# FP4 quantiser of an eight-core layered kernel: rounding by exponent bits in place of threshold comparisons

### Which function is being tuned?

```python
_GRID = jnp.array([0.0, 0.5, 1.0, 1.5, 2.0, 3.0, 4.0, 6.0])
_MID = jnp.array([0.25, 0.75, 1.25, 1.75, 2.5, 3.5, 5.0])

def fp4_quant_dequant(x):
    xb = x.reshape(shape[:-1] + (shape[-1] // 16, 16))
    scale = jnp.max(jnp.abs(xb), axis=-1, keepdims=True) / 6.0
    scale = jnp.maximum(scale, 1e-12)
    xn = xb / scale
    idx = jnp.searchsorted(_MID, jnp.abs(xn))
    q = _GRID[idx] * jnp.sign(xn) * scale
    return q.reshape(shape)

def fp4_linear(x, w):
    return jnp.einsum('bsk,nk->bsn', fp4_quant_dequant(x), fp4_quant_dequant(w))

gate, y = fp4_linear(x, w_gate), fp4_linear(x, w_up)
h = jax.nn.silu(gate) * y
return fp4_linear(h, w_down)
```

### Which lines change?

The quantiser normalises a block as before, by a reciprocal that is now first multiplied by 1 - 2^-22. The signed quotient is then rounded in four VectorE operations: the exponent bits are masked out (an integer operation), the power of two is held at 1 or more and multiplied by 1.5 * 2^22, and that number is added to the quotient and taken off again. Sign and Abs on ScalarE and the nine comparisons and sums on VectorE go. Scaling keeps four steps, the third with two operations; rounding has four steps in place of nine. In the wide attention there are thus 16 steps in place of 26. Buffers of a slot: two wide ones in place of four. The scaled quotient is now waited for on VectorE itself.

```diff
--- before.py
+++ after.py
@@ -1350,8 +1350,8 @@
         self.most, self.sl = most, []
         for i in range(slots):
             self.sl.append({n: k.sb(ctx, f"{name}_{n}{i}", [P, most // (QB if n in ("top", "scale", "inv") else 1)])
-                            for n in ("a", "sign", "t", "q", "top", "scale", "inv")})
-        self.S = {n: k.sem(k.ctx, f"{name}_{n}") for n in ("own", "a", "signed", "q", "done")}
+                            for n in ("a", "lift", "top", "scale", "inv")})
+        self.S = {n: k.sem(k.ctx, f"{name}_{n}") for n in ("own", "q", "done")}
 
     def views(self, j, x):
 
@@ -1366,12 +1366,13 @@
 
         return b, nb, blocks, wide
 
-    SCALE, ROUND = range(0, 4), range(4, 13)
+    SCALE, ROUND = range(0, 4), range(4, 8)
+    EXPONENT, DOWN, HALVES = 0x7F800000, 1.0 - 2.0 ** -22, 1.5 * 2.0 ** 22
 
     def vector_step(self, dve, own, n, j, x):
 
         b, nb, blocks, wide = self.views(j, x)
-        t, q, a, sign = (b[name][:, 0:x.shape[1]] for name in ("t", "q", "a", "sign"))
+        a, lift = (b[name][:, 0:x.shape[1]] for name in ("a", "lift"))
         if n == 0:
             if j >= len(self.sl):
                 dve.wait_ge(self.S["done"], j + 1 - len(self.sl))
@@ -1380,35 +1381,23 @@
             own.link(dve.tensor_scalar(b["scale"][:, 0:nb], b["top"][:, 0:nb], 1.0 / 6.0, 1e-12, ALU.mult, ALU.max))
         elif n == 2:
             own.link(dve.reciprocal(b["inv"][:, 0:nb], b["scale"][:, 0:nb]))
+            own.link(dve.tensor_scalar(b["inv"][:, 0:nb], b["inv"][:, 0:nb], self.DOWN, None, ALU.mult))
         elif n == 3:
-            dve.tensor_tensor(blocks(a), blocks(x), wide(b["inv"]), ALU.mult).then_inc(self.S["a"], 1)
+            own.link(dve.tensor_tensor(blocks(a), blocks(x), wide(b["inv"]), ALU.mult))
         elif n == 4:
-            dve.wait_ge(self.S["signed"], 2 * j + 2)
-            own.did(dve.tensor_scalar(a, t, 1.75, None, ALU.is_gt))
+            own.link(dve.tensor_scalar(lift.bitcast(mybir.dt.int32), a.bitcast(mybir.dt.int32), self.EXPONENT, None, ALU.bitwise_and))
         elif n == 5:
-            own.link(dve.tensor_scalar(q, t, 5.0, 2.0, ALU.is_gt, ALU.mult))
-        elif n in (6, 7):
-            own.link(dve.scalar_tensor_tensor(q, t, (3.5, 2.5)[n - 6], q, op0=ALU.is_gt, op1=ALU.add))
-        elif n == 8:
-            own.link(dve.scalar_tensor_tensor(q, q, 2.0, a, op0=ALU.mult, op1=ALU.add))
-        elif n in (9, 10, 11):
-            own.link(dve.scalar_tensor_tensor(q, t, (1.25, 0.75, 0.25)[n - 9], q, op0=ALU.is_gt, op1=ALU.add))
+            own.link(dve.tensor_scalar(lift, lift, 1.0, self.HALVES, ALU.max, ALU.mult))
+        elif n == 6:
+            own.link(dve.tensor_tensor(a, a, lift, ALU.add))
         else:
-            dve.scalar_tensor_tensor(q, q, 0.5, sign, op0=ALU.mult, op1=ALU.mult).then_inc(self.S["q"], 1)
-
-    def scalar_sign(self, act, j, x):
-
-        b, nb, blocks, wide = self.views(j, x)
-        F = x.shape[1]
-        act.wait_ge(self.S["a"], j + 1)
-        act.activation(b["sign"][:, 0:F], b["a"][:, 0:F], ACT.Sign).then_inc(self.S["signed"], 1)
-        act.activation(b["t"][:, 0:F], b["a"][:, 0:F], ACT.Abs).then_inc(self.S["signed"], 1)
+            dve.tensor_tensor(a, a, lift, ALU.subtract).then_inc(self.S["q"], 1)
 
     def pool_rescale(self, pool, j, x):
 
         b, nb, blocks, wide = self.views(j, x)
         pool.wait_ge(self.S["q"], j + 1)
-        pool.tensor_tensor(blocks(x), blocks(b["q"][:, 0:x.shape[1]]), wide(b["scale"]), ALU.mult).then_inc(self.S["done"], 1)
+        pool.tensor_tensor(blocks(x), blocks(b["a"][:, 0:x.shape[1]]), wide(b["scale"]), ALU.mult).then_inc(self.S["done"], 1)
 
 
 class WideWeights:
@@ -1458,7 +1447,6 @@
     AHEAD = 2
     HALVES = 2
     QUANTISE = {PAIRS * PER // ffn.SLICES * g + 4 * n + 6: (g, n) for g in range(ffn.SLICES) for n in (*Quantiser.SCALE, *Quantiser.ROUND)}
-    SIGN = {PAIRS * PER // ffn.SLICES * g + 4 * Quantiser.SCALE[-1] + 8: g for g in range(ffn.SLICES)}
     plan = {0: ("queries", 0), 2: ("queries", 1), 4: ("keys", 0), 6: ("keys", 1), 8: ("values", 0), 10: ("values", 1)}
 
     def unit(u):
@@ -1747,8 +1735,6 @@
                         exponent(u)
                         if u - 1 in tasks:
                             keep(u - 1)
-                        if u in SIGN:
-                            ffn.qz.scalar_sign(act, SIGN[u], ffn.slice(SIGN[u]))
                     keep_turned(U - 1)
                     act.wait_ge(S["made"], len(tasks) + 1)
                     keep_shares(GROUPS - 1).then_inc(S["kept"], 1)
@@ -2322,7 +2308,6 @@
                         act.wait_ge(S["h"], i - 1)
                     act.activation(a[:, i % 2, :], k.bank[:, i % 2, 0:FFI], ACT.Silu).then_inc(S["silu"], 1)
                 for j in range(MT // GROUP):
-                    qz.scalar_sign(act, j, hs[j])
                     if j < NT:
                         for pair in range(PAIRS):
                             at = ot[:, pair, tok(j)]
```

### Where does the old version spend its time?

The page is one execution under the profiler, slowest core; times in us unless marked ns, Lnnn a source line. Parts: engine busy times, 40 slices in busy tenths (PEclk is TensorE's granted clock), DMA queues, the critical chain, the costliest instruction groups (busy, mean ns, idle before and its releaser), DMA issues. The chain is left out here.

```text
span 1776.0 us, 31598 instructions; the slowest of 8 cores (1761.2 to 1776.0 us)
## 1 busy us (share of the span) xinstructions
PE 1516.0 (85%) x12514; PEld 867.3 (49%) x12514; DVE 1056.2 (59%) x1568; ACT 791.4 (45%) x1391; POOL 235.6 (13%) x218
## 2 busy tenths in 40 slices
PE   7999899489999999997687878779788787788785
PEld 3444499445555555554332632643463363265364
DVE  4824566355666566665757637727655764775664
ACT  4324455145655556554333324324344343444343
POOL 0002012300000000000104204202201211310310
PEclk9989999689999999999778989889899899899888
DMA  7001154120000000004013104102201301310300
GB/s 226 1 21 42 27 170 125 29 62 12 11 18 13 17 11 7 13 1 121 0 24 84 38 22 98 38 13 69 62 14 42 89 2 32 74 38 26 82 19 16
DMA packets 44382, 80.28 MB, mean 45 GB/s; under 512 B 9216, under 2 KB 28432, under 8 KB 42832
## 3 DMA queue, kind: packets, MB, share of 16 engines
q1 hardware_dynamic: 41872, 69.96, 14.4%
q0 software_dynamic: 2368, 8.29, 1.7%
HBM read 48.34 MB, written 5.24 MB: 30 GB/s over the span
## 5 line engine op out<-in xcount | busy, mean ns | idle before, releaser
L1667 DVE TENSOR_REDUCE l2a_top<-banks 128x1 f32<-128x1024 f32 x128 | 156.7, 1225 | 160.7 <-PE banks L1593 148.3
L1603 PEld LDWEIGHTS banks<-ident,l2a_p 128*128 128x128 f32 x1024 | 109.7, 141 | 100.0 <-ACT l2a_p L1723 69.7
L1723 ACT ACTIVATE l2a_p<-banks,l2a_top 128x1024 f32<-128x1024 f32 x128 | 142.7, 1115 | 15.4 <-DVE l2a_top L1667 4.5
L1593 PE MATMUL banks<-l2a_k,l2a_q 64*128 64x512 f32 x512 | 145.9, 648 | 2.0 <-PEq L1525 2.0
L1714 ACT COPY l2a_pt<-banks 128x512 f32<-128x512 f32 x128 | 75.0, 586 | 161.8 <-PE banks L1603 161.8
L1603 PE MATMUL banks<-ident,l2a_p 128*128 128x128 f32 x1024 | 139.9, 280 | 2.5 <-ACT l2a_p L1723 2.5
L1617 PE MATMUL banks<-l2a_pt,l2a_v 128*64 128x256 f32 x1024 | 137.4, 390 | 0.0
L2583 PE MATMUL banks<-l3f_sh,l3f_wq 128*128 128x512 f32 (+4 forms) x192 | 95.8, 583 | 25.9 <-issue 16.7
L2572 PE MATMUL banks<-l3f_sq,l3f_heads 128*16 128x512 f32 (+4 forms) x192 | 85.7, 530 | 9.5 <-ACT l3f_sq L2553 9.5
L1676 DVE COPY l2a_pt<-banks 128x512 f32<-128x512 f32 x128 | 87.1, 680 | 3.4 <-PE banks L1603 3.4
L1617 PEld LDWEIGHTS banks<-l2a_pt,l2a_v 128*64 128x64 f32 x1024 | 63.6, 136 | 51.9 <-issue 25.3
(11 more groups left out here) (431 smaller groups left out, 2909.5 us busy)
## 6 DMA issues: line engine op xcount, KB each, us to landing
l3f_rot<-l3f_straight SPq DMA_DIRECT2D x64, 128.0 KB, 2.3
l3f_wq<-in_l3f_wqk SPq DMA_DIRECT2D x7, 1024.0 KB, 5.8
moe_ew<-in_moe_experts SPq DMA_DIRECT2D x16, 386.0 KB, 5.6
l3f_rot<-l3f_straight SPq DMA_DIRECT2D x48, 104.0 KB, 2.2
l3f_rot<-l3f_straight SPq DMA_DIRECT2D x48, 96.0 KB, 2.2
l2a_q<-l2a_q SPq DMA_DIRECT2D x32, 128.0 KB, 2.3
l3f_wv<-in_l3f_wv SPq DMA_DIRECT2D x7, 512.0 KB, 6.1
l3f_wo<-in_l3f_wo SPq DMA_DIRECT2D x7, 512.0 KB, 3.7
```

The lines of the kernel that those rows point to most:

```text
L1593: ins = pe.matmul(k.bank[:, 2 * (u % 2) + c, :], b.q[r, h ^ c, P * qi:P * qi + P], b.k[r, h, :], start=True, stop=True)
L1603: ins = pe.transpose(k.bank[:, 4 + half, P * c:P * c + P], p[:, u % 2, at:at + P], k.ident[:, :])
L1667: dve.tensor_reduce(top[:, u % 4:u % 4 + 1], two(2 * (u % 2)), AX.X, ALU.max, negate=True).then_inc(S["top"], 1)
L1723: act.activation(p[:, u % 2, :], two(2 * (u % 2)), ACT.Exp, bias=top[:, u % 4:u % 4 + 1], accum_out=total[:, m % 2, i:i + 1]).then_inc(S[" ...
```

### What were the times without the change?

| | us |
|---|---|
| time, median of three runs (1780.53 to 1795.61) | 1780.79 |
| span of the profiled execution, slowest core (core 5; all cores 1761.2 to 1776.0) | 1776.0 |
| PE (TensorE) busy | 1516.0, 85% |
| DVE (VectorE) busy | 1056.2, 59% |
| ACT (ScalarE) busy | 791.4, 45% |
| POOL (GpSimd) busy | 235.6, 13% |
| granted TensorE clock, median of die 0 and of die 1 | 0.922 and 0.928 |

### What was expected?

VectorE's chain was taken to set the fp4 stage's end, TensorE to limit the wide attention. The chain's 16.7 us plus 0.8 for the attention, with clock and mask offsetting, made 17.5 us: 1763.3 us, range 1757 to 1769.

### Faster or slower?

Run time went down by 0.78%.

| | us |
|---|---|
| time after, median of five runs | 1767.5 |
| time before, median of five runs | 1782.91 |
| ratio after to before | 0.9922, 95% interval 0.9899 to 0.9946 |
| span of the profiled execution after, slowest core (core 1; all cores 1734.8 to 1765.7) | 1765.7 |

The change makes the kernel faster by 0.78%, 13.9 us of 1782.91 (interval 9.6 to 18.0). The forecast was 17.5 us.

A forecast was written before the change was run, and what follows sets the result against it.

The forecast's parts named there:

- The size of the chain: VectorE in the fp4 stage: cheaper roundings of the four blocks of h, less dearer scalings, save 16.7 us net.
- The attention: Wide attention, where TensorE is always busy: fewer VectorE and ScalarE operations save 0 to 1.5 us, entered as 0.8.
- TensorE's clock in the tail: End of the fp4 stage: shorter pauses may give TensorE a higher clock, worth perhaps 2 us, offset by the integer mask.
- an integer mask at half the rate: VectorE's rounding of h: a mask at the 892 ns rate would take back 1.5 us.
- The projections of the attention's output: TensorE in the fp4 stage: projections begin about five microseconds sooner and end near 854, before the third and fourth blocks.
- The line of 1%: Whole kernel: faster by over 1%, below 1763.0 us, had chance 0.48; within 1% had 0.50.
- The feared loss of clock in later stages: Stages behind fp4: TensorE's granted clock falls and takes back the gain and more, 1784 us; slower by over 1% had 0.02.

### Why was the prediction right about the chain and wrong by its additions?

**Main cause.** The kernel became faster because VectorE's chain of four scalings and four roundings in the fp4 stage became 16.6 us shorter, and this chain sets when the last block of h is ready. From the first reduction of h to the last rescaling it took 43.8 us before and 27.2 after, on every core. The new rounding in h alone gave a ratio of 0.9916 (0.9873 to 0.9958) to before, against 0.9922 for the whole change; in the attention alone it gave 1.0013 (0.9985 to 1.0041). Rounding every block of h twice put 7.4 us back into the chain, and the last product of the stage started 7.3 us later; the ratio rose to 0.9936 (0.9900 to 0.9972), which points the same way but is not clear of noise.

**The size of the chain: right.** The forecast was 16.7 us: roundings of 7.65 us cut to about 2.95, less 0.33 for each scaling's added multiply. A rounding took 2.94 us. The mask on int32 took 0.53 us, like the float tensor_scalar behind it, and the add and subtract 0.89 each. The Trainium skill, page "VectorE: DVE Perf Modes", section "The perf-mode tier table (the rule you actually need)", gives tensor_scalar on fp32 in SBUF twice the rate of tensor_tensor. By that rule, the trace agrees: from 704 to 1072 columns the tensor_scalar grew by 0.18 us (0.53 to 0.71) and the add by 0.38 (0.89 to 1.27), and about 0.2 us of each does not grow with the columns.

**The attention: right that it gives little, wrong to count 0.8 us.** The forecast added 0.8 us for fewer VectorE and ScalarE steps there. It gave 0: 433.2 us from first to last row maximum before and after. TensorE was busy for all of a 64 us window, and VectorE's wait for its scores grew from 160.7 to 170.7 us: work off the limiting engine had turned into waiting. One thing stays open. From the last row maximum to the first reduction of h it takes 24.2 or 25.9 us in the traces of every kernel, and 25.9 stands on 8 of 16 cores with the old rounding in the attention and on 5 of 32 with the new; no run was made to tell whether that is the change.

**TensorE's clock in the tail: the step that failed.** The forecast said that with shorter pauses TensorE might get a higher clock at the end of the stage, worth perhaps 2 us, set 1.5 us against it for an integer mask at half the rate, and so put the two at nothing. The mask cost nothing extra. The clock gave nothing. The projections of the attention's output did start five microseconds earlier and end before the last blocks, as forecast, and TensorE's pause ahead of the last transposes fell from 7.31 to 3.38 us. Yet the granted clock was 0.52 over the 9 us behind the pause, near the lower of the two levels (1.2 GHz), and before it was 0.58 over the 8 us there; the last transposes took 1.54 us as before, and the last product 5.49 us against 4.50. From the last rescaling to the combine the slowest core took 10.0 us, 1.0 more. That this 1.0 comes of the change is not shown: over the eight cores it is 8.8 to 10.0 us in both kernels, and it was 9.9 or 10.0 on seven cores with the new rounding in the attention alone. The length of the pause alone does not explain 4.50 against 5.49 either, since the longer pause stands before the shorter product; what decides between them stays open.

What removes the low clock is shown by a run. With the full change but ScalarE's two passes over each block of h (Sign and Abs) put back, unread by anyone, the projections ran to 858.25, next to the transposes, and TensorE went on almost without a pause. The last product then took 2.84 or 2.85 us on all eight cores, at a clock of 1.00 on the slowest, and the way from the last rescaling to the combine 7.1 to 8.4 us. That this makes the whole kernel faster is not shown: its ratio of 0.9902 (0.9869 to 0.9935) does not stand clear of 0.9916, and from the combine to the end its slowest core took 891.1 us against 887.2. What the run does show is that ScalarE's relief was no needed part of the gain. The Trainium skill, page "TensorE: Matmul & The Clock Gate", section "What's actually happening", says that TensorE's resting state is the throttled one and that activity lifts it; by that rule the trace agrees, 0.58 and 0.52 behind the pauses of before and after, and 1.00 without one.

**The sum.** The chain gave 16.6 us. Less the 1.0 in the tail of the slowest cores that is 15.6 us, or 0.88%, where 17.5 was forecast: the attention's 0.8 and the tail's 1.0 are missing, and 0.1 of the chain. The measured 13.9 us has an interval of 9.6 to 18.0, so 15.6 fits, and so does 16.6; where the 1.7 us between 13.9 and 15.6 went the runs do not show. The time, 1767.5, lies above the 1763.3 forecast and inside its range. The line of 1% lay 17.8 us below the time before, so the chance of 0.48 for more than 1% rested on the terms beside the chain, which failed.

**What is left.** The slowest core after entered the attention at 383.9 us, that of before at 377.8, behind code that is the same in both. One die came 15 to 20 us later than the other in each trace, die 1 before and die 0 after. Such differences are as large as the gain, so the stretches of the traces carry the explanation and the total does not. The feared loss of clock in later stages did not appear: from the combine to the end the slowest core took 886.3 before and 887.2 after, and the eight cores 882.9 to 903.4 before and 884.2 to 887.6 after.

### What carries over to other kernels?

Price a shorter chain from its rows, link by link: here 16.7 us was forecast and 16.6 measured. Add nothing for the relief of engines that do not set the end, since here it came back as waiting. Do not count on a higher TensorE clock because a pause becomes shorter: at 3.38 us in place of 7.31 the last product still ran at the low clock. Where TensorE has other work that can be placed right ahead of its last product, try that: the product took 2.84 us in place of 4.3 to 5.5. Then measure the whole kernel, since the gain of the stage did not show in its time here.

### What did the runs show of the hardware that was not expected?

- An int32 mask with a bit pattern as its scalar runs on VectorE as fast as a float tensor_scalar: 0.53 us for 128x704 and 0.71 us for 128x1072.
- The same last product of the fp4 stage took 2.84 or 2.85 us on all eight cores where TensorE had work up to just before it, and 4.27 to 5.49 us before and after the change, where TensorE had stood still for 7.3 to 7.9 us and 2.7 to 3.4 us ahead of the last transposes. The length of the pause alone does not set it: on the slowest cores 4.50 us stood behind 7.31 us of pause and 5.49 behind 3.38.
- On a core of the late die, in the layer-1 stage, 64 small matmuls were spread over 11.8 us that took 1.7 us on a core of the other die, with pauses of 1.2 to 1.9 us that the trace puts down to nothing. The two blocks below are the same line on core 5 and core 1 of the kernel before, from the view of one line. Why this befell one die at a time stays open; no run was made for it.

```profile
L1128 PE MATMUL banks<-l1a_v,l1a_pt x64: 261/311/365, 328.2 to 340.0; 64*64 64x64 f32 x64
```

```profile
L1128 PE MATMUL banks<-l1a_v,l1a_pt x64: 218/218/267, 319.3 to 321.0; 64*64 64x64 f32 x64
```
